# New plan constants for the instruction orders of an eight-layer kernel: fall of the clock assumed at a share of 0.42 instead of 0.38

**Profile.** The page is one execution under the profiler, slowest core; times in us unless marked ns, Lnnn a source line. Parts: engine busy times, 40 slices in busy tenths (PEclk is TensorE's granted clock), DMA queues, the critical chain, the costliest instruction groups (busy, mean ns, idle before and its releaser), DMA issues.

```text
span 1121.4 us, 25222 instructions
## 1 busy us (share of the span) xinstructions
PE 1057.3 (94%) x8956; PEld 823.8 (73%) x8956; DVE 741.8 (66%) x1787; ACT 645.3 (58%) x1397; POOL 295.4 (26%) x384
## 2 busy tenths in 40 slices
PE   5999999999999999999998998999899998999998
PEld 4777787776777667777565555988887877778897
DVE  3766769857877768776888884553475548756342
ACT  1443454565455764544766777654347786786653
POOL 0233343323232120333121123031430007412244
PEclk8999999999999899999999897999889999998999
DMA  7600000000000000000000004588855521000000
GB/s 267 194 1 1 1 20 1 21 1 11 2 2 11 12 11 1 11 1 2 11 21 2 12 27 176 181 282 270 298 172 170 185 72 38 11 11 2 11 11 11
DMA packets 43178, 71.40 MB, mean 64 GB/s; under 512 B 6768, under 2 KB 30384, under 8 KB 42800
## 3 DMA queue, kind: packets, MB, share of 16 engines
q1 hardware_dynamic: 41008, 65.59, 18.0%
q0 software_dynamic: 2048, 4.20, 1.2%
HBM read 60.39 MB, written 9.18 MB: 62 GB/s over the span
## 4 chain that ended last, share of the span: by engine, by line
PE 73%; DVE 12%; DMA 5%; issue 4%; SPq 2%; ACT 2%; POOL 2%; POOLq 0%; ACTq 0%; DVEq 0%
PE bank L1394 6%; PE bank L1262 5%; PE bank L974 4%; PE bank L921 4%; PE bank L1166 4%; PE bank L905 4%; DVE nm_sb L1990 4%; PE bank L963 3%; PE bank L1272 3%; PE bank L1131 3%; PE bank L1016 3%; PE bank L1110 2%; PE bank L919 2%; PE bank L1151 2%; DVE raw_sb L1825 2%
## 5 line engine op out<-in xcount | busy, mean ns | idle before, releaser
L1990 DVE TENSOR_REDUCE nm_sb<-bank 128x1 fp32r<-128x512 f32 x256 | 160.2, 683 | 40.7 <-PE bank L1131 40.5
L1594 ACT ACTIVATE pb_sb<-bank 128x512 f32<-128x512 f32 x256 | 138.7, 601 | 52.4 <-PE bank L1151 51.9
L2296 POOL TENSOR_TENSOR ps_sb<-pb_sb 128x512 f32<-128x512 f32 x64 | 82.5, 1291 | 182.4 <-ACT pb_sb L1479 96.2
L1262 PE MATMUL bank<-xgT_sb,stream_sb 128*128 128x128 f32 x736 | 96.3, 283 | 4.2 <-ACT xgT_sb L1633 4.2
L2259 POOL TENSOR_SCALAR rt_sb<-mv_sb 128x2 f32<-128x2 f32 (+1 forms) x64 | 12.4, 194 | 330.1 <-DVE mv_sb L2022 120.9
L2111 DVE SCALAR_TENSOR_TENSOR hb_sb<-bank,stream_sb,gl_sb 128x128 f32<-128x128 f32 x184 | 54.7, 345 | 66.8 <-ACT gl_sb L1642 66.8
L1825 DVE TENSOR_REDUCE raw_sb<-bank 128x2 f32<-128x512 f32 x128 | 81.6, 684 | 23.3 <-PE bank L932 22.9
L1479 ACT ACTIVATE pb_sb<-bank 128x512 f32<-128x512 f32 x128 | 69.6, 597 | 47.4 <-PE bank L963 46.6
L1262 PEld LDWEIGHTS bank<-xgT_sb,stream_sb 128*128 128x128 f32 x736 | 89.0, 196 | 8.7 <-issue 4.3
L1642 ACT ACTIVATE gl_sb<-bank,stream_sb 128x128 f32<-128x128 f32 x184 | 56.7, 365 | 49.7 <-PE bank L1262 47.7
L1394 PE MATMUL bank<-fw_sb,hb_sb 128*128 128x128 f32 x576 | 78.1, 279 | 0.2 <-DVE nm_sb L2183 0.2
(11 more groups left out here) (325 smaller groups left out, 2538.2 us busy)
## 6 DMA issues: line engine op xcount, KB each, us to landing
stream_sb<-in_experts SPq DMA_DIRECT2D x46, 772.0 KB, 5.2
ctxT_sb<-in_ctxT SPq DMA_DIRECT2D x16, 256.0 KB, 2.8
slots_in<-on_sb SPq DMA_DIRECT2D x2, 1472.0 KB, 9.5
xg_sb<-slots_in SPq DMA_DIRECT2D x46, 64.0 KB, 3.5
slots_out<-yt_sb SPq DMA_DIRECT2D x46, 64.0 KB
fw_sb<-in_fw SPq DMA_DIRECT2D x6, 384.0 KB
ctxN_sb<-in_ctxN SPq DMA_DIRECT2D x8, 256.0 KB, 2.7
x_sb<-in_x SPq DMA_DIRECT2D x8, 128.0 KB, 6.2
```

Of the source, the lines that this page charges most:

```text
L1262: m = mm(dst[:, (2 * k + i) * P:(2 * k + i + 1) * P], stream[:, a % NW, at + f * P:at + (f + 1) * P], xgT[:, a % NW, :], start=(k == i == ...
L1594: f(pb2[:, n % 3, c, :], tile(("B.st", u, m_, c))[:, :], ACT.Exp, scale=SC2).then_inc(S["B_p"], 1)
L1990: v.tensor_reduce(nm[:, u % 2, n % 2, at:at + 1], tile(("B.score", u, n, c))[:, :], AX.X, ALU.max, negate=True).then_inc(S["B_mx"], 1)
L2296: g.tensor_tensor(ps0[:, q, :, :], pb[:, :, 0, :], pb[:, :, 1, :], ALU.add).then_inc(S["L_xb"], 1)
```

**Old kernel.**

- time, median of 3 runs: 1118.2 us (1115.82 to 1123.77)
- the profiled execution: 1123.18 us, span 1121.4 us
- TensorE (PE) busy: 1057.3 us, 94%
- VectorE (DVE) busy: 741.8 us, 66%
- ScalarE (ACT) busy: 645.3 us, 58%
- GpSimd (POOL) busy: 295.4 us, 26%
- mean granted TensorE clock: 0.968 of full speed

**Reference program.**

```python
x = x + _L0_xattn_ref(_layernorm(x), ctx, ...)       # 16 heads of 64 over ctx (8, 256, 256), one extra null key
x = x + _L0_ffn_ref(_layernorm(x), ...)              # token shift, relu squared, sigmoid gate
x = x + _L1_xattn_ref(_layernorm(x), ctx, lens, ...) # rmsnorm, matmul, scan over ctx, gather
x = x + _L1_ffn_ref(_layernorm(x), ...)              # tanh(x @ w @ a1 @ a2 + bias)
x = x + _L2_xattn_ref(_layernorm(x), ctx, ...)       # 16 heads of 8, keys of ctx and of x
x = x + _L2_ffn_ref(_layernorm(x), ...)              # 8 experts 128-512-128, the top 2 of each token
x = x + _L3_xattn_ref(ctx, _layernorm(x), mask, ...) # 8 heads of 16 over ctx, masked
x = x + _L3_ffn_ref(_layernorm(x), ...)              # 8 experts and a shared one 128-256-128, all computed
```

**Modification.** Only constants that `plan()` reads are changed, so the same instructions are issued, but in another order on each engine and with other PSUM banks. `QUIET` goes from 0.38 to 0.42, `LOAD` of PE from 2.5 to 2.6 and of POOL from 2.5 to 2.4. Nearly all of the entries of `EARLIER` take other values; the new table was planned under disturbances twice as wide. Entries for `A.tr`, `C.v`, `L.score` and `L.spr` are new, and `A.lo` and `R.pos` go. An entry is multiplied by `PULL` (0.017), so a difference of 60 in it is worth one microsecond of modelled start.

```diff
-LOAD = {"PE": 2.5, "ACT": 2, "DVE": 0.8, "POOL": 2.5, "SP": 1.0}
+LOAD = {"PE": 2.6, "ACT": 2, "DVE": 0.8, "POOL": 2.4, "SP": 1.0}
...
-WINDOW, QUIET, BUSY = 3.413, 0.38, 0.77
+WINDOW, QUIET, BUSY = 3.413, 0.42, 0.77
 PULL, SWITCH, TURN = 0.017, 0.5, 0.15
-EARLIER = {"A.apply": -2, "A.exp": -18, "A.fin": -9, "A.hi": 18.5, "A.lo": -5, "A.mT": -101.5, "A.max": -6,
-           "A.min": -11.5, "A.nneg": 6, "A.null": 3.5, "A.nulp": 0.5, "A.oT": 18, "A.out": -4, "A.pn": -3,
...
-           "L.on": -84.5, "L.ont": -1, "L.proj": 6.5, "L.st": -6.5, "L.take": 9, "L.tb": 1.5, "L.tm": 28,
-           "L.tn": -42.5, "L.turn": 8.5, "L.val": -13, "L.y": 8.5, "M.gl": 23.5, "M.h": -5, "M.in": -7, "M.out": 8,
...
-           "X.tr": 10, "X.xT": 5, "Y.out": 2, "late": 67.5}
+EARLIER = {"A.apply": -0.5, "A.exp": -8, "A.fin": -10.5, "A.hi": 21.5, "A.mT": -91, "A.max": -3.5, "A.min": -10,
+           "A.nneg": 22.5, "A.null": 3.5, "A.nulp": 1.5, "A.oT": 19.5, "A.out": -0.5, "A.pn": -3.5, "A.proj": 6,
...
+           "L.on": -128.5, "L.ont": -30, "L.proj": 7.5, "L.score": -2.5, "L.spr": 0.5, "L.st": -41.5, "L.take": 5,
+           "L.tb": -25, "L.tm": 10, "L.tn": -203, "L.turn": -16.5, "L.val": -12, "L.y": 10, "M.gl": 9, "M.h": -77,
+           "M.in": -3.5, "M.out": -2, "N.apply": 56, "N.rs": -0.5, "N.stat": -131, "N.tr": 12.5, "N.v3": -64,
...
+           "X.tr": 6, "X.xT": 16, "Y.out": 21.5, "late": 186}
```

More of the change, by code:

```diff
@@ new lines @@
+EARLIER = {"A.apply": -0.5, "A.exp": -8, "A.fin": -10.5, "A.hi": 21.5, "A.mT": -91, "A.max": -3.5, "A.min": -10,
+           "A.nneg": 22.5, "A.null": 3.5, "A.nulp": 1.5, "A.oT": 19.5, "A.out": -0.5, "A.pn": -3.5, "A.proj": 6,
+           "A.ps": -73, "A.rm": -4.5, "A.rr": 18, "A.rs": 101, "A.score": -1, "A.sel": -4.5, "A.stat": -18,
+           "A.sum": 2, "A.tr": -3.5, "A.turn": 2.5, "A.val": -0.5, "A.value": 6.5, "A.vout": -64, "A.xT": 64.5,
+           "A.xb": -32.5, "A.yrs": -46.5, "A.ysb": 15.5, "A.yst": -4, "B.exp": 1, "B.fin": 6, "B.hi": 19, "B.lo": 1,
+           "B.mTr": -5, "B.max": -2, "B.oe": -26, "B.on": 9, "B.ont": 19.5, "B.proj": 1.5, "B.qk": -6.5,
+           "B.st": -5.5, "B.take": -3, "B.tb": 2, "B.tn": 6, "B.turn": -0.5, "B.val": 1.5, "B.y": 15.5,
+           "C.L1": -17.5, "C.L1f": -3, "C.apply": 6, "C.ext": -129, "C.ka": 27, "C.kr": 1, "C.l1x": -10, "C.lb": 4.5,
+           "C.lt": -80.5, "C.rs": -44.5, "C.sh": 17.5, "C.stat": 3, "C.th": -51, "C.v": 0.5, "C.v2": -2.5,
+           "C.v2e": -5, "C.x2": 26, "C.xT": 8.5, "C.xb": 46.5, "C.xf": 2.5, "C.xk": -57.5, "C.xp": 35, "D.bd": -4.5,
+           "D.bds": -36, "D.dep": -3, "D.deps": -21.5, "D.eq": -2.5, "D.gsel": 8, "D.hps": -3, "D.pb": -44,
+           "D.pd": -2, "D.pdb": 23, "D.rp": -167.5, "D.ss": 23, "F.acc": -42.5, "F.h": 33, "F.in": -81.5,
+           "F.out": 19, "F.ty": 7.5, "F.wh": 15.5, "F.wl": -128, "F.xh": -59.5, "F.xl": 7.5, "G.add": 26,
+           "G.get": 90, "L.exp": 14, "L.fin": 48, "L.hi": -23.5, "L.lo": 20, "L.mTr": -70, "L.max": -15, "L.oe": 13,
+           "L.on": -128.5, "L.ont": -30, "L.proj": 7.5, "L.score": -2.5, "L.spr": 0.5, "L.st": -41.5, "L.take": 5,
+           "L.tb": -25, "L.tm": 10, "L.tn": -203, "L.turn": -16.5, "L.val": -12, "L.y": 10, "M.gl": 9, "M.h": -77,
+           "M.in": -3.5, "M.out": -2, "N.apply": 56, "N.rs": -0.5, "N.stat": -131, "N.tr": 12.5, "N.v3": -64,
+           "N.vt": 4, "N.xT": 22, "N.xb": -50.5, "P.bias": -482, "P.casts": -38.5, "P.comb": -26.5, "P.copy": -110.5,
+           "P.null": -67, "P.scale": -34, "P.sums": -4, "R.acc": -22, "R.apply": 36, "R.bias": 20, "R.dl": -218.5,
+           "R.ex": -5.5, "R.gt": 4.5, "R.gts": -13, "R.lg": 14.5, "R.put": 83, "R.rank": -63, "R.rs": -59.5,
+           "R.slot": 8.5, "R.stat": -38, "R.tr": 7.5, "R.xT": 12.5, "S.bias": 207.5, "S.brow": 72, "S.ctxN": 10,
+           "S.ctxT": 193, "S.fill": 41, "S.first": 155.5, "S.fourth": 5, "S.last": 134, "S.later": 14, "S.lrow": 160,
+           "S.mask": 161.5, "S.out": -32, "S.second": 44, "S.store": 146.5, "S.third": 99.5, "S.tile": 132,
+           "X.tr": 6, "X.xT": 16, "Y.out": 21.5, "late": 186}
```

**Outcome.** Run time went up by 0.95%.

With the new constants the kernel takes 1128.09 us (median of 20 runs, 1123.22 to 1132.59) against 1116.67 us before (20 runs, 1112.21 to 1126.05). The ratio is 1.0095, with a 95% interval of 1.0072 to 1.0117: 11 us slower. A median is of all executions, while a ratio and a mean clock leave out those more than 1.5% above the fastest of their kernel: none here, 5 of the 25 of the kernel before beside the first four experiments, and none to four of each experiment's own.

The account below looks back on a forecast made before the run. The prediction took TensorE to bound the kernel and summed 1118.2 us, less 9 for avoided clock falls, plus 3 for added waits, to 1112 us, with a range of 1099 to 1128.

Parts of the forecast that it names:

- TensorE bounds the kernel: Whole kernel: TensorE busy 1057.3 of 1121.4 us; only its 64 us idle and the lower clock's cost can be won.
- The new plan avoids a quarter of the falls of the clock: Mainly where layer 2 attention and experts mix: fewer thin stretches of TensorE, a quarter of the falls avoided, 9 us less.
- 36 us of full-speed time to win from: Whole kernel: mean granted clock of 0.968 over 1121.4 us leaves 36 us not granted, in about ten falls.
- Reordering moves some waits onto TensorE: On TensorE: trading order for density adds some waits for VectorE and ScalarE, 3 us more.
- The strongest way to the other side: Clock and layer 3 row maxima: 7 us of clock, 7 of waits, 1132 us; slower by over 1% had chance 0.18.

Follow-up runs that it names:

- the first four experiments: Against the kernel before: new constants up to 500 us alone 1.0018, from 700 on 1.0055, from 640 on 1.0141; old order with late second-half scatter 0.9989.

**Why the prediction was wrong.**

The prediction was 1112 us, faster by 6 us, with 1128 us as the upper end; the kernel took 1128.09 us and is 11 us slower.

**The main cause.** From 784 to 1008 us, while the second half of layer 2's experts and then attention of layer 3 run, the new order leaves TensorE thinner, in clock above all and in idle time. Busy time times granted clock, summed over 784 to 896 and 896 to 1008 us, is the work that TensorE gets done there, counted at full rate. In the new kernel it is 96.90 x 0.92 + 104.76 x 0.94 = 188 us. The old order has 101.72 x 0.92 + 104.96 x 0.98 = 196 us in its profiled execution, and 100.33 x 0.97 + 106.59 x 1.00 = 204 and 100.41 x 0.97 + 104.97 x 1.00 = 202 us in two other executions in which that part of the order is the old one. Kernels that are new in some of that part have 193 (nine entries), 189 (new from 700 to 880 us), 186 (new from 700 on) and 178 (new from 640 on, the slowest of its executions). Each number is of one execution. The granted clock falls eight times there in the new kernel, and three, two and two times in those with the old order. The work put off is done behind 1008 us, with TensorE already full. That the loss comes in with the later part of the order, and not with the first half, is shown by runs: new constants up to 500 us of modelled time (the plan's own) alone give a ratio of 1.0018 (0.9966 to 1.0070), new ones from 640 on alone 1.0141 (1.0086 to 1.0197). Nine entries that set only when the dense layer 3 expert steps run, with the rest as before, already give 1.0117 (1.0060 to 1.0174).

**TensorE bounds the kernel, and an order can win only idle time and clock.** That was right. The matmuls are the same 8956, and what moved are just those two: 71.1 us idle instead of 64.1 in the profiled executions, and a mean clock of 0.968 over 22 runs against 0.977 over 20.

**The new plan avoids a quarter of the falls of the clock: 9 us less.** This step failed, in its sign. The prediction took what the plan assumes for what it gets: that a plan made for a clock that falls more readily leaves fewer thin stretches. The mean clock went down by 0.009, or by 0.007 if three slower runs of the kernel before are counted in. Among 20 runs of the kernel before, each 0.01 of mean clock goes with 7.7 us, and with 9.0 us among 10 on another chip; so the clock takes an estimated 5 to 8 of the 11 us. Seen from the other side, the line through those 20 runs puts the old order at 1122 us at a clock of 0.968, where the new one takes 1128: some 6 us that the mean clock doesn't explain. So the clock has about half of the loss or somewhat more. That split is an estimate from runs side by side, as no kernel held the clock while the order changed.

**36 us of full-speed time to win from.** The reading of the page was right, but it was one profiled execution, and a slow one of the kernel before (1123.18 us against a median of 1116.67). At the usual clock of 0.977 it is 26 us, so even a quarter of it would have been 6 or 7. The prediction let each of them cost a full us. By the runs, 0.01 of mean clock, which is 11 us of full-speed time, goes with 7.7 to 9.0, so it is 0.7 to 0.8. The slow profile also made the two profiles look alike in clock (0.968 and 0.971), where the means over many runs are not.

**Reordering moves some waits onto TensorE: 3 us more.** The sign was right and the size too small: 7 us in the profiled pair. Nor were they spread waits for VectorE and ScalarE: 5 of the 7 lie between 780 and 800 us, where TensorE waits 3.07 us for the weights of an expert tile and then 3.80 us for the next tile's transposed rows. The wait for the row maxima of layer 3 is 7.6 us in both kernels.

**The strongest way to the other side, falls that don't follow the model, and longer waits of layer 3, 1132 us.** The first half of it is what happened, and its size was right; the longer waits named there didn't come. It had been given too little weight.

**How a thin stretch is made.** In the changed kernel the waits of 3.07 and 3.80 us are followed by a granted clock of 0.61 from 784 to 786 us and of 0.50 from 796 to 798 us. Another case is seen where nine entries of the table, those of the layer 3 experts, are the only ones changed. In the old order the attention step finds its operand ready, and dense expert matmuls follow at full clock. In the new one it stands ahead of them in TensorE's queue before VectorE has made the operand; TensorE waits 2.01 us, and behind that wait the granted clock is at the lower of its two levels, 1.2 GHz of 2.4: eight dense matmuls take 1.91 us where the old order has 1.05. Over 924 to 952 us the clock is 0.82 instead of 1.00. The changed kernel hasn't this very fall, so it stands as an example. The Trainium skill, "TensorE: Matmul & The Clock Gate", section "HAM oscillation — how this bites in real kernels", describes waits for transfers, about 3 to 5 us long, between groups of matmuls, after which the next group starts at half rate. This trace agrees on the slow group behind a wait, here after 2.01 us and for VectorE. That section charges half of the time spent at the lower level. By it 0.01 of mean clock, 22 us at the lower level, would cost 11 us, an estimate; the runs here show 7.7 to 9.0, and they decide.

**A theory that was tested in part.** The changed kernel routes the second half of the tokens later and scatters them 6 us later, and SyncE, which loads the expert tiles, stops for 5.3 us until that scatter has landed. The waits of 3.07 and 3.80 us of TensorE follow. With the old order and 5 us of idle work on GpSimd ahead of that scatter the ratio was 0.9989 (0.9933 to 1.0045). So the late scatter alone is not what costs the 11 us; up to 5 us of it can't be ruled out. But in that run SyncE didn't stop for the scatter, so the cost of the stop itself stays untested. It isn't needed for a loss: with new constants from 700 on, or from 700 to 880 us, there is no such stop, and both are slower than the kernel before.

**What stays open.** The parts don't add up. New constants from 700 us of modelled time on give a ratio of 1.0055 (1.0008 to 1.0102), the layer 3 expert entries alone 1.0117, and new constants from 700 to 880 us alone 1.0198 (1.0148 to 1.0248). Each mixture puts a table behind a state that it wasn't made for, which may be why; no run shows it. So the runs show the part of the order that loses the time, not which entry of the new table, or whether the higher share, the wider disturbances or the other weights, led to it.

**What to carry to other kernels.**

Where an order is planned on a model, the assumption built into the plan doesn't settle what the chip will do; read which engine gets thin in which stretch of the new order. The run with nine entries suggests keeping independent dense matmuls to put between the steps that wait for another engine, rather than saving them for the end: the end was full at full clock here, and the middle paid. Before a term is sized from a clock or a wait in one profile, see where that execution's time lies among the others: here it was 6 us above the median, as much as the whole forecast gain. When a suspected delay is put into the old kernel, see in the trace that the engines behind it stop as they do in the new one: here SyncE didn't. And tables of priorities that were searched together are better swapped together: a single family of nine cost as much as all, and the new constants for a middle stretch alone twice as much.

**What the runs showed of the hardware.**

The time of one and the same program followed its granted clock from run to run: over 20 runs of the kernel before, 1107.6 to 1123.7 us, by 7.7 us for each 0.01. That line takes the spread of the 20 times (their standard deviation) from 4.8 to 2.9 us, so much of it goes with how long the clock was down, and one kernel in one order had executions at 0.965 and at 0.983 of mean clock.

Waits of TensorE of 1.94, 2.01, 3.07 and 3.80 us were followed by stretches of 2 us at a granted clock of 0.50 to 0.54. One of 1.49 us, with dense matmuls ahead of it, was not.
